# Rebuilt end of a one-core transformer kernel: maxima by head groups, half of them beside the exponentials

**Trace summary.** The page is one execution under the profiler, slowest core; times in us unless marked ns, Lnnn a source line. Parts: engine busy times, 40 slices in busy tenths (PEclk is TensorE's granted clock), DMA queues, the critical chain, the costliest instruction groups (busy, mean ns, idle before and its releaser), DMA issues.

```text
span 2107.4 us, 31897 instructions
## 1 busy us (share of the span) xinstructions
PE 1917.6 (91%) x12224; PEld 1199.5 (57%) x12224; DVE 1281.6 (61%) x3097; ACT 1132.0 (54%) x2141; POOL 269.0 (13%) x401
## 2 busy tenths in 40 slices
PE   3978999989999899988999999998999989998687
PEld 1656666446664566636765466645666456663334
DVE  3862676457673685746765576745857368563633
ACT  1833654647536474375645566464753657436162
POOL 4021010030101301021010301003010120101001
PEclk7989999999999999999999999999999999999698
DMA  5707000043000610007000250004300070000000
GB/s 161 238 27 199 1 6 1 1 115 106 11 1 1 173 48 11 1 15 205 1 11 1 80 141 6 6 1 128 93 11 1 1 199 22 6 1 1 1 6 6
DMA packets 44769, 107.68 MB, mean 51 GB/s; under 512 B 6077, under 2 KB 7114, under 8 KB 44106
## 3 DMA queue, kind: packets, MB, share of 16 engines
q1 hardware_dynamic: 43946, 103.55, 17.2%
q0 software_dynamic: 672, 2.10, 0.3%
HBM read 61.59 MB, written 44.04 MB: 50 GB/s over the span
## 4 chain that ended last, share of the span: by engine, by line
PE 61%; DVE 13%; ACT 7%; issue 4%; DMA 4%; POOL 3%; SPq 1%; DVEq 0%; POOLq 0%; ACTq 0%
PE ps L694 15%; PE ps L686 13%; PE ps L513 5%; PE ps L522 5%; DMA rotated<-lo 4%; ACT pt L916 4%; PE ps L657 3%; PE ps L498 3%; PE ps L617 3%; PE ps L532 2%; DVE nm L1163 2%; PE ps L499 2%; DVE pb L1119 2%; PE ps L641 1%; DVE nm L1110 1%
## 5 line engine op out<-in xcount | busy, mean ns | idle before, releaser
L926 ACT ACTIVATE hid<-ps,f0b 128x512 f32<-128x512 f32 x288 | 196.1, 688 | 308.4 <-PE ps L686 288.9
L1163 DVE TENSOR_REDUCE nm<-ps 128x4 f32<-128x2048 f32 x128 | 293.1, 2290 | 74.9 <-PE ps L617 74.9
L876 ACT ACTIVATE pb<-ps,nm 128x128 f32<-128x128 f32 (+3 forms) x512 | 268.6, 532 | 121.1 <-DVE nm L1110 120.4
L694 PEld LDWEIGHTS ps<-f0w,hid 128*128 128x128 f32 x2304 | 270.4, 192 | 36.8 <-issue 33.5
L694 PE MATMUL ps<-f0w,hid 128*128 128x128 f32 x2304 | 285.8, 279 | 0.0
L1110 DVE TENSOR_REDUCE nm<-ps 128x1 f32<-128x128 f32 (+3 forms) x512 | 233.2, 485 | 65.7 <-PE ps L499 59.3
L916 ACT ACTIVATE pt<-ps 128x1024 f32<-128x1024 f32 x256 | 239.7, 1023 | 43.4 <-PE ps L645 43.4
L686 PE MATMUL ps<-xta,f0w 128*128 128x512 f32 x504 | 239.3, 606 | 2.2 <-ACT xta L853 2.2
L347 POOL TENSOR_SCALAR rstd<-mv 128x2 f32<-128x2 f32 x128 | 28.0, 219 | 1639.6 <-DVE mv L1052 1638.0
L498 PE MATMUL ps<-ks,qs 128*128 128x128 f32 (+3 forms) x512 | 204.4, 401 | 0.0
L1269 DVE SCALAR_TENSOR_TENSOR acc<-ps,comb,acc 128x128 f32<-128x128 f32 x416 | 116.9, 344 | 136.3 <-PE ps L694 136.1
(11 more groups left out here) (153 smaller groups left out, 2608.5 us busy)
## 6 DMA issues: line engine op xcount, KB each, us to landing
qs<-rotated SPq DMA_DIRECT2D x128, 256.0 KB, 4.9
rotated<-hi SPq DMA_DIRECT2D x40, 512.0 KB, 6.2
rotated<-lo SPq DMA_DIRECT2D x40, 512.0 KB, 7.0
ks<-rotated SPq DMA_DIRECT2D x64, 256.0 KB, 6.3
f0w<-f0w SPq DMA_DIRECT2D x2, 2304.0 KB
x<-x SPq DMA_DIRECT2D x8, 256.0 KB, 2.6
f1w<-f1w SPq DMA_DIRECT2D x2, 1024.0 KB
out<-x POOLq DMA_DIRECT2D x8, 256.0 KB, 2.4
```

The source lines that it names most:

```text
L694: last = pe.matmul(ps[:, y_bank(k, b, e), m * P:m * P + P], hid[e % 2][:, f, m * P:m * P + P], g["w2"][:, e, f, :], start=(f == 0), stop=( ...
L876: act.activation(pb[:, h % 2, SEG[i]:SEG[i] + n], ps[:, u % 4, 0:n], ACT.Exp, bias=nm[:, u % 8:u % 8 + 1], accum_out=sums[:, h % 2, i:i + ...
L926: act.activation(hid[e % 2][:, m, :], ps[:, 4 + u % RING, :], ACT.Gelu_apprx_tanh if k == "b" else ACT.Gelu, bias=g["b1"][:, e, m:m + 1]). ...
L1163: dve.tensor_reduce(nm1[:, i, :, hq], ps[:, 0:GROUPS, :], AX_X, ALU.max, negate=True).then_inc(c_nm, 1)
```

**Old kernel.**

| what | value |
| --- | --- |
| time, median of 3 | 2111.7 us (2109.43 to 2111.8) |
| the profiled execution, its time | 2109.44 us |
| its span in the trace | 2107.4 us |
| busy: TensorE, VectorE, ScalarE, GpSimd | 91%, 61%, 54%, 13% |
| mean granted TensorE clock | 0.964 of full |
| stretch 1960 to 1980 us: TensorE, VectorE, ScalarE busy of 20 us | 12.70, 14.68, 2.06 us; clock 0.54 |
| stretch 2020 to 2040 us: the same | 18.48, 3.38, 20.00 us; clock 1.00 |
| stretch 2040 to 2060 us: the same | 9.55, 7.91, 7.52 us; clock 0.84 |

**Computes.**

```python
# _layernorm(x): (x - mean) / sqrt(var + eps), over the 128 channels
def _L1_attn_ref(x, w_Q, w_K, w_V):            # stage c
    ...
    scores = jnp.einsum('bhtd,bhsd->bhts', q, k) / jnp.sqrt(jnp.asarray(HD, x.dtype))
    probs = jax.nn.softmax(scores, axis=-1)
    attn = jnp.einsum('bhts,bhsd->bhtd', probs, v)
    return attn.transpose(0, 2, 1, 3).reshape(Bs, Ts, H * HD)

def _L1_ffn_ref(x, rW1, rb1, rW2, rb2, We1, be1, We2, be2):   # stage d
    ...
    for e in range(E):
        xi = x * token_mask[..., e:e + 1]
        h = jax.nn.gelu(xi @ We1[e] + be1[e], approximate=False)
        yo = h @ We2[e] + be2[e]
        out = out + yo * combine_w[..., e:e + 1]
    return out

x = x + _layernorm(_L0_attn_ref(_layernorm(x, axis=-1), ...), axis=-1)   # a
x = x + _layernorm(_L0_ffn_ref(_layernorm(x, axis=-1), ...), axis=-1)    # b
x = x + _layernorm(_L1_attn_ref(_layernorm(x, axis=-1), ...), axis=-1)   # c
x = x + _layernorm(_L1_ffn_ref(_layernorm(x, axis=-1), ...), axis=-1)    # d
```

**Patch.** Everything up to the last attention of stage c is left as it was; the end is written anew.

- The maxima of sequence 7 are taken by head groups. Eight quads cover the first two groups, and are spread between the router and the experts of stage d of sequence 6. The other 32 score tiles ("singles", one head each, two PSUM banks in turn) are computed and reduced one by one inside the main part, four for every two exponentials, through the first eight of its sixteen steps. The maxima rows are split and turned in three goes instead of one.
- The scores of the main part rotate through two pairs of banks instead of three, and the weighted values go to one bank instead of two in turn.
- The copies that stack queries and keys (8 of them) all move to ScalarE and ahead of stage d's channel copy; the split of `clo` moves up in VectorE's list, between the norm statistics and the scaling of sequence 6's stage c output.
- The fourth expert of sequence 6 runs after the main part, beside the last stage c norm of sequence 7; sequence 6's last norm follows it.
- Sequence 7's stages c and d use `x0` as their residual buffer in place of `x3`, and `xta` in place of `xtb` in stage d.

The diff, cut to its core. Helpers that only choose a bank or a buffer are left out in part, and so are the lines that call them.

```diff
@@ -176,6 +177,8 @@
         v0 = sb("v0", [P, NB, KV0 * D0])
         vs = sb("vs", [P, NB, H1, D1 + 1])
         combt = nc.alloc_sbuf_tensor_at("combt", [E0 + 1, T], F32, offset=top[0])
+        mrows = [nc.alloc_sbuf_tensor_at(f"mrow{n}", [P, T], F32R, offset=r_h[0] + 2048 * n) for n in range(2)]
+        nm1e = nc.alloc_sbuf_tensor_at("nm1e", [P, NB, GROUPS, HQ], F32, offset=r_h[0] + 4096)
         mrow = nc.alloc_sbuf_tensor_at("mrow", [P, T], F32R, offset=top[0])
         top[0] += 4 * T
         sel, turn = sb("sel", [P, 4, P], F32R), sb("turn", [P, HQ, P], F32R)
...
+        def s_bank(k, b):
+            return 6 if ending(k, b) else SBANK
+        def rh_bank(b, f):
+            return 5 + f if ending("d", b) else RHBANK[f]
+        def up_bank(k, b, u):
+            if ending(k, b):
+                return 4 + u % 2 if u < 3 * NF else u - 3 * NF
+            return 4 + u % RING
         def xt_bank(k, b):
+            if ending(k, b):
+                return 4
             if k == "a" or k == "c" and isinstance(b, int) and b == NSEQ - 1:
                 return 5
             return YBANK if k == "c" else SBANK
...
@@ -361,14 +393,15 @@
             def c_residual(b):
-                pool.wait_ge(pool_dma, 16 * b + 16)
+                if b < NSEQ - 1:
+                    pool.wait_ge(pool_dma, 16 * b + 16)
                 pool.wait_ge(res_done["b"], b + 1)
                 pool.nop(nofuse=True)
-                pool.tensor_copy(x3[:], x2[:]).then_inc(c_x3, 1)
+                pool.tensor_copy(x3[:] if b < NSEQ - 1 else x0[:], x2[:]).then_inc(c_x3, 1)
             def out(b):
                 pool.wait_ge(res_done["d"], b + 1)
-                pool.dma_start(out_dram[b], x3[:]).then_inc(pool_dma, 16)
+                pool.dma_start(out_dram[b], x3[:] if b < NSEQ - 1 else x0[:]).then_inc(pool_dma, 16)
             def routing(k, b):
...
@@ -425,11 +458,11 @@
             norm_scale("co", last - 1)
             norm_scale("di", last - 1)
             routing("d", last - 1)
-            norm_scale("do", last - 1)
-            out(last - 1)
             c_residual(last)
             norm_scale("co", last)
             norm_scale("di", last)
+            norm_scale("do", last - 1)
+            out(last - 1)
             routing("d", last)
             norm_scale("do", last)
             out(last)
...
@@ -807,16 +841,134 @@
                 b_router(b)
                 experts_and_attention("b", b, c, 2, following)
+            def quad(c, v):
+                hq, i = v // NB, v % NB
+                if v == 0:
+                    pe.wait_ge(c_qst, HQ * c + HQ)
+                    pe.wait_ge(c_kst, HQ * c + HQ)
+                else:
+                    pe.wait_ge(c_nm, QUADS * c + v)
+                for g in range(GROUPS):
+                    rows = slice(32 * g, 32 * g + 32)
+                    last = pe.matmul(ps[:, g, :], qst[rows, hq, i * P:i * P + P], kst[rows, hq, :],
+                                     start=True, stop=True)
+                last.then_inc(c_s1, 1)
+            def singles(v, count):
+                for n in range(v, v + count):
+                    hq, i, g = 2 + n // (NB * GROUPS), n // GROUPS % NB, n % GROUPS
+                    rows = slice(32 * g, 32 * g + 32)
+                    if n >= 2:
+                        pe.wait_ge(e_nm, n - 1)
+                    pe.matmul(ps[:, n % 2, :], qst[rows, hq, i * P:i * P + P], kst[rows, hq, :],
+                              start=True, stop=True).then_inc(e_s1, 1)
+            def turn_rows(c, n):
+                pe.wait_ge(c_nmp, c + n + 1)
+                if n > 0:
+                    pe.wait_ge(c_mrow, c + n)
+                pe.nop(nofuse=True)
+                for t in range(NB):
+                    last = pe.transpose(ps[:, 2, t * P:t * P + P],
+                                        nmw[:, t].bitcast(F32).rearrange("p g s -> p (g s)"), ident[:])
+                last.then_inc(c_mt_ps, 1)
+            def main_end(b, d):
+                def scores(w):
+                    hg, kb, gp = w // 8, (w // 2) % 4, w % 2
+                    if w >= 2:
+                        pe.wait_ge(c_exp, 32 * b + w - 1)
+                    if w % 8 == 0 and hg != 1:
+                        pe.wait_ge(c_mrow, b + max(hg, 1))
+                    rows_of = mrow if hg < 2 else mrows[hg - 2]
+                    for g in range(2):
+                        rows = slice(64 * gp + 32 * g, 64 * gp + 32 * g + 32)
+                        pe.matmul(ps[:, 3 + 2 * (w % 2) + g, :], kst[rows, hg, kb * P:kb * P + P], qst[rows, hg, :],
+                                  start=True, stop=False)
+                    for g in range(2):
+                        rows = slice(64 * gp + 32 * g, 64 * gp + 32 * g + 32)
+                        last = pe.matmul(ps[:, 3 + 2 * (w % 2) + g, :], turn[rows, hg, :], rows_of[rows, :],
+                                         start=False, stop=True)
+                    last.then_inc(c_s2, 1)
+                def weighted_values(y):
+                    hg, kb = y // 4, y % 4
+                    pe.wait_ge(c_exp, 32 * b + 2 * y + 2)
+                    if y == 0:
+                        pe.wait_ge(f_acc["d"], E1 * d + E1 - 1)
+                    elif kb == 0:
+                        pe.wait_ge(c_z, 4 * b + hg)
+                    for g in range(4):
+                        last = pe.matmul(ps[32 * g:32 * g + D1 + 1, 7, :], vs[:, kb, 4 * hg + g, :],
+                                         pt1[:, (2 * y + g // 2) % 4, g % 2, :],
+                                         start=(kb == 0), stop=(kb == NB - 1), skip_group_check=True)
+                    last.then_inc(c_pv, 1)
+                for y in range(16 + 1):
+                    if y < 16:
+                        scores(2 * y)
+                        if y in range(1, 8):
+                            singles(4 * y, 2)
+                        scores(2 * y + 1)
+                    if y >= 1:
+                        weighted_values(y - 1)
+                    if y < 8:
+                        singles(4 * y + 2, 2)
+                    if y == 5:
+                        turn_rows(b, 1)
+                    if y == 9:
+                        turn_rows(b, 2)
             def phase_end(d, c):
+                pieces = expert_pieces(E1)
+                ups = [p for p in pieces if p[0] == "up"]
+                downs = [p for p in pieces if p[0] == "down"]
+                def pieces_of(some):
+                    for what, e, m in some:
+                        piece("d", d, what, e, m)
                 c_project(c)
                 c_project_keys(c)
                 c_project_values(c)
+                for u in range(len(STACKS)):
+                    c_stacks(c, u)
+                quad(c, 0)
                 to_channels("d", d)
-                pe.wait_ge(c_lo, c + 1)
                 d_router(d)
-                d_logits(d, expert_pieces(E1))
-                experts_and_attention("d", d, c, 2, None)
+                quad(c, 1)
+                d_logits(d, ups)
+                pieces_of(ups[2:4])
+                quad(c, 2)
+                pieces_of(ups[4:8])
+                quad(c, 3)
+                pieces_of(downs[:3])
+                piece("d", d, "weights", 0, 0)
+                quad(c, 4)
+                piece("d", d, "bias", 0, 0)
+                pieces_of(downs[3:4])
+                quad(c, 5)
+                pieces_of(ups[8:12])
+                quad(c, 6)
+                pieces_of(downs[4:8])
+                quad(c, 7)
+                pieces_of(downs[8:12])
+                turn_rows(c, 0)
+                singles(0, 2)
+                main_end(c, d)
+                pe.wait_ge(e_nm, SINGLES)
+                pieces_of(ups[12:13])
+                c_out(c)
+                pe.wait_ge(c_mrow, c + 3)
+                pe.wait_ge(c_exp, 32 * c + 32)
+                pieces_of(ups[13:16])
+                pieces_of(downs[12:16])
             pe.wait_ge(s_ident, 16)
             to_channels("a", 0)
@@ -838,7 +990,6 @@
             pe.wait_ge(xt_ready["c"], NSEQ)
             c_out(NSEQ - 2)
             phase_end(NSEQ - 2, NSEQ - 1)
-            c_out(NSEQ - 1)
             to_channels("d", NSEQ - 1)
             d_router(NSEQ - 1)
             d_logits(NSEQ - 1, expert_pieces(E1))
...
@@ -998,6 +1149,32 @@
                         exp_table()
                 c_main(c)
+            def stacks_end(c):
+                for u, stack in enumerate(STACKS):
+                    act.wait_ge(c_stack_ps, len(STACKS) * c + u + 1)
+                    for bank, (hq, keys) in enumerate(stack):
+                        act.activation((kst if keys else qst)[:, hq, :], ps[:, bank, :],
+                                       ACT.Copy).then_inc(c_kst if keys else c_qst, 1)
+            def main_end(b):
+                def rows(n):
+                    act.wait_ge(c_mt_ps, b + n + 1)
```

(147 more changed lines are left out.)

4 lines of the change are left out of this document (2 added, 2 removed).

**Predicted.** VectorE's maxima were taken to set the pace where the change acts. The terms -36 + 10.6 + 4 - 3 gave -24 us, so 2111.7 us became about 2088 us, range 2076 to 2100 us.

**Outcome.** New time over old: 0.9897, so faster.

The changed kernel takes 2089.53 us (median of 4; 2083.77 to 2092.69), the one before 2110.81 us beside it. The ratio is 0.9897 with a 95% interval of 0.9874 to 0.9919: 1.0% faster. The profiled execution took 2089.12 us, its span is 2087.1 us.

What follows compares the result with a forecast made beforehand.

Steps and rivals of the forecast that it cites:

- The main part begins about 36 us earlier: Ahead of the exponentials: eight quads removed, six output pieces moved and remaining quads started earlier were to save about 36 us.
- The eight missing steps: Ahead of the exponentials: eight of sixteen quads removed, 8 x 3.20 = 25.6 us saved.
- The six output pieces behind the last quad: Expert pieces between last quad and main part, 5.5 us, were to move beside the reductions or behind the main part.
- the earlier start of the first eight quads: Remaining quads, spread through the router's chain, were to start earlier and win an estimated 5 us.
- The main part gives back 10.6 us for the single maxima: First eight steps of the main part: 3.2 us each instead of 1.87, costing 10.6 us.
- One bank fewer for the scores, one for the values and two more turns (transposes of the maxima) cost 4 us: Main part: fewer banks for scores and values and two more turns of the maxima, an estimated 4 us lost.
- 3 us are gained behind the main part: After the main part: the kept expert fills TensorE, so the router's four matmuls run at full clock; 3 us gained.
- Sequence 6's last norm: Near the end: this norm was to fit into VectorE's wait for the last router; no separate size given.
- The time before minus the sum: Whole kernel: 2111.7 us before, less 24 us, was to give about 2088 us.
- steps of 5 us in the first half: Main part, slower case: singles serialise with the exponentials, steps take 5 us instead of 1.87, 25 us given back.
- 12 us on top: Stage d of sequence 6, slower case: the stacks hold it up by over 12 us; with slow steps, 2118 us.

**Why the prediction was right.**

The mechanism was forecast rightly. Its terms were less exact than their sum, which came near by two errors that cancel. The forecast was 2088 us, 24 us less than before; measured were 2089.5 us, 21 us less. The main cause of the gain is that eight of the sixteen steps in which VectorE takes the maxima of the last sequence no longer stand ahead of the exponentials. With all sixteen put back ahead, and the rest as changed, the main part began 26.2 us later and was 9.5 us shorter, and the kernel took 2101.3 us instead of 2089.5. The earlier start of the main part has two smaller causes, each measured by putting it back alone: the stacking copies ahead of stage d (11.0 us) and the fourth expert behind the main part (6.4 us). The three sum to 43.6 us, close to the 40.9 us measured together.

Point by point, with the distances counted from the last instruction that both kernels share (the landmark, the projection of sequence 7's queries) to the end of the trace:

- *The main part begins about 36 us earlier.* It began 40.9 us earlier. The eight missing steps gave the 25.6 us that were forecast (26.2 when put back). The six output pieces behind the last quad were put at 5.5 us and gave 4.5. The mis-sized term is the earlier start of the first eight quads, guessed at 5 us and measured at 10.8: the first quad begins 20.5 us sooner than before and the router's chain runs between the quads. With the stacking copies put back behind the router, the main part began 11.0 us later, some of it a stall that this experiment made itself.
- *The main part gives back 10.6 us for the single maxima.* Without the singles it was 9.55 us shorter, so the term holds in sum. Its mechanism holds too: a step (two exponentials, four single maxima) is bound by four reductions of 0.686 us and by the two engines' turns with only two banks; with reductions of 32 instead of 512 elements the step fell from 3.52 to 2.52 us. The step itself was forecast too short, at 3.2 us: at full clock it takes 3.52, and in the changed kernel's traced execution the clock was 0.84 over the first half, where three steps took 4.5 to 4.7 us. Counted from the old step of 1.87 us, as the forecast did, eight steps of 3.52 would cost 13.2 us. That 9.55 comes out so near to 10.6 is in part luck: without the singles a step still takes 2.20 us and more in the mean, and that difference falls under the next term. The main part as a whole was forecast to grow by 14.6 us and grew by 17.6.
- *One bank fewer for the scores, one for the values and two more turns (transposes of the maxima) cost 4 us.* This term too was sized at half of what came; what the scores lose is a pair of banks, not one. Together with what the clock did there, it came to 8.1 us: the main part without any single took 40.7 us against 32.6 before. With the third pair of score banks back it took 35.3 us; so 5.4 us hang on that pair, of which 2.8 lie in the first four steps, where a lower granted clock (0.76 against 0.86, and 1.00 before) has a part that was not isolated. At full clock a step is 2.20 us with two pairs and 1.88 us with three. I had taken ScalarE's wait for the scores to be all but hidden. This cost was 4.1 us too small and the gain above 4.9 us too small, so the sum came out better than its terms; that is luck.
- *3 us are gained behind the main part.* 2.7 us were: the router's four matmuls took 1.98 us instead of 3.78, and with the fourth expert put back they took 3.78 again and the stretch grew by 2.75 us. But in three other kernels with the expert in the same place (short reductions; no singles; no singles and three pairs of banks) these matmuls took 2.97 to 3.55 us, at granted clocks of 0.55 to 0.64, and only 1.1 to 1.3 us of the stretch were gained. So the term depends on whether the clock holds there; with one trace of each kernel it stays open whether the kernel or the execution decides that. Sequence 6's last norm fitted into VectorE's wait, as forecast: VectorE still waited 1.61 us for the router's logits behind it.
- *The time before minus the sum.* The end became 26.0 us shorter in the traces, the median time only 21.3 us. The difference lies in the part that was not touched: the landmark came at 1925.5 us before and at 1931.2 us after. Among eight traces with the same list up to that point it was reached between 1925.27 and 1931.55 us. That is chance of the execution, not the change: the two ends are the kernel with short reductions and the one without singles and with three pairs of banks, which differ only behind that point. The clock has a part in it: between 200 and 1900 us TensorE was busy for 1610.95 us before and 1618.30 us in the changed kernel's traced execution, at a mean granted clock of 0.99 and 0.98. It isn't the whole cause, since the kernel with the stacks put back was busy for 1619.66 us at 0.98 there and still reached the point at 1926.59 us; what else takes part stays open.

The windows of 200 to 1900 us, before first, then after (columns: stretch, length, busy us and count of PE, PEld, DVE, ACT, POOL, granted clock, DMA share, GB/s):

```profile
200.00:1900.00 1700.00, 1610.95 (x10453) 1022.99 (x10451) 1087.22 (x2636) 956.40 (x1835) 206.25 (x298) 0.99 0.16 44
```

```profile
200.00:1900.00 1700.00, 1618.30 (x10408) 1031.11 (x10407) 1085.38 (x2630) 951.72 (x1831) 204.93 (x297) 0.98 0.16 44
```

The Trainium skill ("TensorE: Matmul & The Clock Gate", section "What's actually happening") says that the window over which the activity behind the clock is watched runs freely and is not reset when a kernel starts, so that the place of a clock change varies between runs of one kernel. The traces fit this, with up to 6.3 us between executions of the same instructions and mean clocks of 0.98 and 0.99; that this is the reason no run here shows.

The prediction named a way to a slower end, steps of 5 us in the first half. It was not idle: with the fourth expert put back five steps ran at half clock and took 5.15 us each, and the main part, all but untouched, grew by 6.65 us; with the stacks put back three steps did. In the changed kernel's traced execution none did. The 2118 us that the prediction gave for that way doesn't follow from its own terms: 25 us in place of 10.6, and 12 us on top, give 2114 us.

**What to carry to other kernels.**

Where one engine's chain stands alone ahead of another engine's, split its work by what the second needs first and run the rest beside it; even with each step stretched from 1.87 to 3.52 us, eight steps moved were worth more (26.2 us when put back) than they cost (9.55 us). Count the buffers that the new overlap takes from the loop it joins: without the third pair of score banks a step took 2.20 instead of 1.88 us even where nothing was added to it. And keep a piece of independent matrix work for the last serial norm: moved there, one expert shortened the stretch ahead of the exponentials by 6.4 us and made the end no longer. That it keeps TensorE's clock for what follows is not certain: the end gained 2.7 us in the changed kernel, but 1.1 to 1.3 us in three of its variants. One bound on the first rule: the eight steps moved had run at half clock, one every 3.20 us. At full clock they come every 2.91 us, so eight would take 23.3 us, an estimate; no run puts all sixteen ahead at full clock.

**What the runs showed of the hardware that was not expected.**

- The pitch of the reductions depends on TensorE's clock although VectorE does the work: 3.20 us at half clock (wait 0.91 us), 2.91 us at full clock (wait 0.62 us), since the matmuls of the next quad lie in the wait (0.80 us at half clock, 0.51 at full).
- TensorE stayed at half clock for thirty microseconds in which the trace shows it busy 28.46 us of 30; the same list at full clock has 3.52 us a step instead of 5.15. This loop, in which two engines take turns, was thus seen at either level. What lets it out of the slow one was not settled.
- Work that fills TensorE ahead of a dependent piece did not always keep its clock: behind the same 3.84 us of expert matmuls and two gaps of 0.9 and 0.6 us, the router's four matmuls took 1.98 us in three kernels (clock 1.00) and 2.97 to 3.55 us in three others (0.55 to 0.64).
- Between executions the untouched 1925 us differ by up to 6.3 us, over a quarter of the gain measured here (21.3 us); a change in the end is better read from a landmark just ahead of it.
